# NF4 decoding on eight cores: scales spread by TensorE, a later gather, later places of y, SiLU and multiply

## The edit

The scales of the first seven units (gate and up) are no longer loaded already repeated over the partitions (128 KB a unit): eight rows of them (56 KB) and an 8 x 128 matrix of ones (4 KB) are loaded, and four products of TensorE write the repeated scales to the PSUM banks 2 to 5, from which VectorE reads them. The other seven units' scales are one transfer behind group 4, the down scales one transfer as before. The gather of the adapter weight waits until group 1 has landed. TensorE runs 32 products whose result is not used between the arrival of x and the wait for the gather. The copy of y moves from place (3, 3) to (4, 1), SiLU and multiply of the first batches to later places. In loop turn 1 the last three steps of group 0 stand ahead of the first steps of group 1.

```diff
@@ -39,7 +39,10 @@
 BLOCKS = UNIT // P
 PAIR_TILES = MT // 2
 DN_SHARE = BLOCKS // 2 * P
-SC_CHUNKS = ((0, 1), (1, 4), (4, 9), (9, 14), (14, 21))
+SC_ROWS = 8
+SC_BANKS = (2, 3, 4, 5)
+SPREAD_UNITS = 2 * len(SC_BANKS) - 1
+SC_CHUNKS = ((SPREAD_UNITS, GU_UNITS), (GU_UNITS, UNITS))
 
 GROUPS = 1 + (UNITS - 1) // 2
 LAST = GROUPS - 1
@@ -64,13 +67,13 @@
 READ_LAST = I32
 FRONT, BACK = 4, 3
 SLOTS = GROUPS + 1
-SILU_AT = {(4, 1): 0, (4, 2): 1, (5, 1): 2, (6, 0): 3, (7, 0): 4, (8, 0): 5, (9, 0): 6, (9, 1): 7}
-MUL_AT = {(4, 3): 0, (5, 1): 1, (5, 3): 2, (6, 2): 3, (7, 2): 4, (8, 2): 5, (9, 2): 6, (9, FRONT): 7}
+SILU_AT = {(5, 0): 0, (5, 2): 1, (6, 0): 2, (6, 3): 3, (7, 1): 4, (8, 0): 5, (9, 0): 6, (9, 1): 7}
+MUL_AT = {(5, 2): 0, (5, FRONT): 1, (6, 2): 2, (7, 1): 3, (7, 3): 4, (8, 2): 5, (9, 2): 6, (9, FRONT): 7}
 ADD_AT = {(10, 1): 0, (11, 2): 1}
-Y_AT = (3, 3)
+Y_AT = (4, 1)
 
 QUADS = -(-FT // 4)
-WAIT_FOR_Q, WAIT_FOR_QI = 10, 9
+WAIT_FOR_COND, WAIT_FOR_Q, WAIT_FOR_QI = 32, 10, 9
 HALF = H // 2
 
 
@@ -86,7 +89,7 @@
     return (u + 1) // 2
 
 
-def build(nc, first, x_t, cond_w, nf_q, sc_gu, sc_dn, w1_g, w1_u, w1_d, lora_a, lora_b, lora_ad, lora_bd, wq_gu, wq_dn, rows,
+def build(nc, first, x_t, cond_w, nf_q, sc_rows, spread, sc_gu, sc_dn, w1_g, w1_u, w1_d, lora_a, lora_b, lora_ad, lora_bd, wq_gu, wq_dn, rows,
           ident, out):
     with ExitStack() as ctx:
         top = [-(-nc.sbuf_base // 64) * 64]
@@ -132,6 +135,7 @@
 
         r_gu = region(GU_UNITS * 2 * P * 4)
         scale_gu = at("scale_gu", r_gu, [P, GU_UNITS * 2 * P], F32)
+        scale_rows = at("scale_rows", r_gu, [SC_ROWS, SPREAD_UNITS * 2 * P], F32)
         wqg = at("wqg", r_gu, [P, HK, 2 * I1], F32)
         wqd = at("wqd", r_gu + HK * 2 * I1 * 4, [P, IK, H], F32)
         assert HK * 2 * I1 + IK * H <= GU_UNITS * 2 * P
@@ -158,6 +162,7 @@
         ht = own("ht", [P, MT, S], F32, MT * S * 4)
         x1t = own("x1t", [P, HK, S], F32, HK * S * 4)
         ident_f = own("ident_f", [P, P], F32, P * 4)
+        spread_f = own("spread_f", [SC_ROWS, P], F32, P * 4)
         lane = own("lane", [P, 1], I32, 32)
         index = own("index", [P, 4], I32, 32)
         assert top[0] <= nc.sbuf_usable_end, (top[0], nc.sbuf_usable_end)
@@ -180,6 +185,7 @@
         first_in = [sem(f"first_in{i}") for i in range(2)]
         q_in = [sem(f"q_in{i}") for i in range(RING)]
         scale_in = [sem(f"scale_in{i}") for i in range(len(SC_CHUNKS))]
+        scale_rows_in, spread_in, pe_scale = (sem(n) for n in ("scale_rows_in", "spread_in", "pe_scale"))
         cond_in, a_in, b_in, ad_in, bd_in = (sem(n) for n in ("cond_in", "a_in", "b_in", "ad_in", "bd_in"))
         w1_in = [sem(f"w1_in{k}") for k in range(HK)]
         w1d_in, wq_in, rows_in = (sem(n) for n in ("w1d_in", "wq_in", "rows_in"))
@@ -223,6 +229,9 @@
             g = group_of(u)
             return ring[:, place(g, (u - first_unit(g)) * UNIT, (u - first_unit(g) + 1) * UNIT)]
 
+        def scale_psum(g):
+            return ps[:, SC_BANKS[g], 0:len(h_batch(g)) * 2 * P]
+
         def h_batch(j):
             return [u for u in units_of(j) if u < GU_UNITS]
 
@@ -242,7 +251,7 @@
                 a, b = SC_CHUNKS[i]
                 if a < GU_UNITS:
                     n = slice(a * 2 * P, b * 2 * P)
-                    sp.dma_start(scale_gu[:, n], sc_gu[:, n]).then_inc(scale_in[i], 16)
+                    sp.dma_start(scale_gu[:, n], sc_gu).then_inc(scale_in[i], 16)
                 else:
                     n = slice((a - GU_UNITS) * DN_SHARE, (b - GU_UNITS) * DN_SHARE)
                     sp.dma_start(scale_dn[:, n], sc_dn[:, n]).then_inc(scale_in[i], 16)
@@ -262,24 +271,23 @@
 
             sp.dma_start(ring.bitcast(I32)[:, 0:HEAD + half(0)], first).then_inc(first_in[0], 16)
             sp.dma_start(code(0, 1, I32), nf_q[0][:, half(0):2 * half(0)]).then_inc(first_in[1], 16)
+            sp.dma_start(spread_f[:], spread).then_inc(spread_in, 16)
+            sp.dma_start(scale_rows[:], sc_rows).then_inc(scale_rows_in, 16)
             load_q(1)
-            load_scales(0)
             load_q(2)
             sp.dma_start(xt[:], x_t.rearrange("k p s -> p k s")).then_inc(x_in, 16)
-            load_scales(1)
             load_q(3)
-            load_scales(2)
             load_q(4)
+            load_scales(0)
             load_q(5)
             sp.dma_start(ident_f[:], ident).then_inc(ident_in, 16)
-            load_scales(3)
             load_w1g(0)
             load_q(6)
             sp.wait_ge(pe_y, 1)
             load_w1u(0)
             load_q(7)
             load_q(8)
-            load_scales(4)
+            load_scales(1)
             load_q(9)
             load_w1g(1)
             load_w1u(1)
@@ -311,6 +319,7 @@
 
             pool.iota(lane[:], pattern=[[0, 1]], base=0, channel_multiplier=1).then_inc(lane_done, 1)
             pool.wait_ge(index_done, 4)
+            pool.wait_ge(q_in[1], 16)
             gather(cond_f[:], cond_w, 0, cond_in)
             pool.wait_ge(pe_y, 1)
             gather(a_f[:], lora_a, 1, a_in)
@@ -353,9 +362,11 @@
                                         ).then_inc(y_done, 1)
                     if (g, i) in SILU_AT:
                         silu_h(SILU_AT[g, i])
+                    if g == 1 and i < BACK:
+                        step(1, FRONT + i, 0)
                     if g < GROUPS:
                         step(0, i, g)
-                    if g >= 1 and i < BACK:
+                    if g >= 2 and i < BACK:
                         step(1, FRONT + i, g - 1)
 
             act_.wait_ge(pe_t, 1)
@@ -400,7 +411,10 @@
                     if u == a:
                         dve.wait_ge(scale_in[i], 16)
                 dve.wait_ge(step_done[h][len(CHAIN) - 1], g + 1)
-                if u < GU_UNITS:
+                if u < SPREAD_UNITS:
+                    dve.wait_ge(pe_scale, g + 1)
+                    scale = scale_psum(g)[:, (u - first_unit(g)) * 2 * P:(u - first_unit(g) + 1) * 2 * P]
+                elif u < GU_UNITS:
                     scale = scale_gu[:, u * 2 * P:(u + 1) * 2 * P]
                 else:
                     scale = scale_dn[:, (u - GU_UNITS) * DN_SHARE:(u - GU_UNITS + 1) * DN_SHARE]
@@ -439,11 +453,13 @@
                         h_mul(MUL_AT[g, i])
                     if (g, i) in ADD_AT:
                         add_x(ADD_AT[g, i])
+                    if g == 1 and i < BACK:
+                        step(0, FRONT + i, 0)
                     if g < GROUPS and i < FRONT:
                         step(1, i, g)
                     if g >= 2 and i == 1:
                         weights(g - 2, 1)
-                    if g >= 1 and i < BACK:
+                    if g >= 2 and i < BACK:
                         step(0, FRONT + i, g - 1)
                 if g >= 1:
                     weights(g - 1, 0)
@@ -534,8 +550,16 @@
                     elif n == BLOCKS - 1:
                         mm.then_inc(pe_unit, 1)
 
+            pe.wait_ge(spread_in, 16)
+            pe.wait_ge(scale_rows_in, 16)
+            for g in range(len(SC_BANKS)):
+                us = h_batch(g)
+                pe.matmul(scale_psum(g), spread_f[:], scale_rows[:, us[0] * 2 * P:(us[-1] + 1) * 2 * P],
+                          start=True, stop=True).then_inc(pe_scale, 1)
+            pe.wait_ge(x_in, 16)
+            for _ in range(WAIT_FOR_COND):
+                pe.matmul(ps[:, Y_BANK, 0:S], xt[:, 0, :], xt[:, 1, :], start=True, stop=True)
             pe.wait_ge(cond_in, 16)
-            pe.wait_ge(x_in, 16)
             for o in range(HK):
                 for k in range(HK):
                     mm = pe.matmul(ps[:, Y_BANK, o * S:(o + 1) * S], cond_f[:, k * H + o * P:k * H + (o + 1) * P],
@@ -691,7 +715,8 @@
     dn_q = dn_q.reshape(P, DN_UNITS, BLOCKS // 2, 2, P).transpose(1, 0, 3, 2, 4).reshape(DN_UNITS, P, UNIT)
     nf_q = np.concatenate([gu_q, dn_q])
     gu_s = np.stack([hidden_rows(v[n].reshape(M0, 8)) for n in ("L0_ffn_gate_absmax", "L0_ffn_up_absmax")], axis=1)
-    sc_gu = np.repeat(gu_s.transpose(3, 0, 1, 2).reshape(8, -1), 16, axis=0)
+    gu_s = gu_s.transpose(3, 0, 1, 2).reshape(SC_ROWS, -1)
+    sc_gu = np.repeat(gu_s[:, SPREAD_UNITS * 2 * P:], P // SC_ROWS, axis=0)
     dn_s = v["L0_ffn_down_absmax"].reshape(HK, P, PAIR_TILES, 4).transpose(3, 0, 2, 1)
     sc_dn = np.repeat(dn_s.reshape(4, -1), 32, axis=0)
 
@@ -713,6 +738,8 @@
         "cond_w": v["L0_cond_weight"].transpose(0, 2, 1).reshape(-1, HK, P, 8, HK, 16).transpose(0, 2, 1, 4, 3, 5
                                                                                               ).reshape(-1, HK * H),
         "nf_q": nf_q,
+        "sc_rows": gu_s[:, :SPREAD_UNITS * 2 * P],
+        "spread": np.repeat(np.eye(SC_ROWS, dtype=np.float32), P // SC_ROWS, axis=1),
         "sc_gu": sc_gu,
         "sc_dn": sc_dn,
         "w1_g": np.pad(v["L1_cond_W_gate"].T, ((0, 0), (0, FPAD - F1))).reshape(HK, P, FPAD),
```

## What the kernel has to compute

```python
x = x + _L0_ffn_ref(_L0_cond_ref(x, L0_cond_weight, itok_B_3_7), gate_q, gate_absmax, up_q, up_absmax, down_q, down_absmax)
x = x + _L1_ffn_ref(_L1_cond_ref(x, W_gate, ..., lora_indices, 0), w_gate, s_wgate, w_up, ..., inv_inter)

# x (8, 128, 512) f32; one adapter index for each batch row
_L0_cond_ref:  y = einsum('bsi,boi->bso', x, weight[adapter_ids])          # weight (8, 512, 512)
_L0_ffn_ref:   W = NF4_CODE[q].reshape(-1, 64) * absmax[:, None]           # gate, up (1792, 512), down (512, 1792), q int32
               h = silu(y @ Wg.T) * (y @ Wu.T);  return h @ Wd.T
_L1_cond_ref:  gate/up = x @ W.T + 0.5 * (x @ A.T) @ B.T                    # F = 1376, LoRA rank 16, chosen per row
               act = silu(gate) * up;  return act @ W_down.T + 0.5 * (act @ A_down.T) @ B_down.T
_L1_ffn_ref:   x in bf16, smoothed, rounded to 8-bit steps per row; gate, up (256), silu, clip, rounded again; down
```

## Baseline

| | us |
|---|---|
| median of 3 (lowest to highest) | 150.06 (150.02 to 150.21) |
| the profiled execution's own time | 150.14 |
| its span on the slowest core, core 2 (all cores) | 148.4 (145.1 to 148.4) |
| busy: TensorE, VectorE, ScalarE | 109.7, 89.2, 80.1 |
| SyncE's transfers and the gathers, 8 to 75 us from the start | 290 to 364 GB/s |
| gather of the adapter weight: issue, issue to landing | 4.51, 11.3 |
| w1g and w1u loads, issue to landing (median) | 23.9, 24.5 |
| y on TensorE: start, busy | 19.29, 6.23 |

### Its profile

One profiled execution on the slowest core, in us unless ns is written; L12 is line 12 of the kernel. 1 busy time (PEld: TensorE's weight loads), 2 busy tenths in 40 slices (PEclk: granted clock), 3 DMA queues, 4 the chain that ended last, 5 costly groups with the idle time before them and its releaser, 6 DMA issues.

```text
span 148.4 us, 1781 instructions; the slowest of 8 cores (145.1 to 148.4 us)
## 1 busy us (share of the span) xinstructions
PE 109.7 (74%) x716; PEld 96.9 (65%) x716; DVE 89.2 (60%) x149; ACT 80.1 (54%) x98; POOL 14.2 (10%) x16
## 2 busy tenths in 40 slices
PE   0000078089986868686769999999999999998882
PEld 0000088089985858575669999999999735466762
DVE  0646695999289999999969946006910400019152
ACT  3649697985799999999999910000002100031210
POOL 0300000850000000000000000594000000000000
PEclk9999999758988888888867888888888888888887
DMA  5999999999999999999999995000000000000002
GB/s 129 285 314 316 322 291 307 343 348 324 322 335 377 321 330 352 333 323 314 303 278 314 267 240 231 11 0 4 0 0 0 4 0 0 0 0 0 0 0 71
DMA packets 8087, 28.61 MB, mean 193 GB/s; under 512 B 640, under 2 KB 1680, under 8 KB 7568
## 3 DMA queue, kind: packets, MB, share of 16 engines
q1 hardware_dynamic: 7696, 26.62, 55.6%
q0 software_dynamic: 384, 1.89, 4.1%
HBM read 28.25 MB, written 0.26 MB: 192 GB/s over the span
## 4 chain that ended last, share of the span: by engine, by line
PE 49%; DVE 25%; DMA 13%; ACT 7%; SPq 3%; issue 1%; DVEq 0%
PE ps L549 16%; DVE ring L394 13%; DMA ring<-in_nf_q 13%; PE ps L530 10%; PE ps L609 8%; DVE ring L409 8%; ACT ring L339 6%; PE ps L515 5%; PE ps L602 2%; PE ps L651 2%; PE ps L636 2%; PE ps L566 2%; DVE ht L417 1%; SPq L245 1%; PE ps L644 1%
## 5 line engine op out<-in xcount | busy, mean ns | idle before, releaser
L339 ACT ACTIVATE ring<-ring 128x1024 f32<-128x1024 f32 (+4 forms) x77 | 72.0, 1011 | 7.4 <-DMA ring<-in_nf_q 5.2
L394 DVE TENSOR_SCALAR ring<-ring 128x1024 f32<-128x1024 f32 (+4 forms) x77 | 48.0, 669 | 10.8 <-DMA ring<-in_nf_q 7.5
L515 PE MATMUL ps<-yt,ring 128*128 128x128 f32 x224 | 32.8, 314 | 12.4 <-DVE ring L409 7.8
L515 PEld LDWEIGHTS ps<-yt,ring 128*128 128x128 f32 x224 | 30.9, 224 | 14.3 <-DVE ring L409 9.5
L541 PE MATMUL ps<-xt,cond_f 128*128 128x128 f32 x32 | 6.2, 384 | 19.3 <-DMA xt<-in_x_t 19.3
L549 PE MATMUL ps<-x1t,w1g 128*128 128x128 f32 x88 | 19.6, 309 | 0.0
L549 PE MATMUL ps<-x1t,w1u 128*128 128x128 f32 x88 | 19.4, 308 | 0.0
L530 PE MATMUL ps<-ht,ring 128*128 128x128 f32 x112 | 17.1, 325 | 2.2 <-DVE ring L409 1.6
L541 PEld LDWEIGHTS ps<-xt,cond_f 128*128 128x128 f32 x32 | 6.1, 296 | 19.3 <-issue 19.3
L530 PEld LDWEIGHTS ps<-ht,ring 128*128 128x128 f32 x112 | 16.4, 237 | 2.6 <-DVE ring L409 1.8
L409 DVE SCALAR_TENSOR_TENSOR ring<-ring,scale_gu 128x1024 f32<-128x1024 int32 (+1 forms) x15 | 17.2, 1146 | 0.0
(11 more groups left out here) (55 smaller groups left out, 70.9 us busy)
## 6 DMA issues: line engine op xcount, KB each, us to landing
ring<-in_nf_q SPq DMA_DIRECT2D x10, 1024.0 KB, 22.1
w1g<-in_w_g SPq DMA_DIRECT2D x4, 704.0 KB, 23.9
w1u<-in_w_u SPq DMA_DIRECT2D x4, 704.0 KB, 24.5
w1d<-in_w_d SPq DMA_DIRECT2D x2, 1280.0 KB, 24.7
scale_dn<-in_sc_dn SPq DMA_DIRECT2D x1, 1792.0 KB, 27.0
scale_gu<-in_sc_gu SPq DMA_DIRECT2D x2, 640.0 KB, 20.2
consts<-in_rows SPq DMA_DIRECT2D x1, 1152.0 KB, 17.0
wqg<-in_wq_gu SPq DMA_DIRECT2D x1, 1024.0 KB, 17.4
```

What stands on the lines that cost most here:

```text
L339: act_.activation(code(g, h, written), code(g, h, read), ACT.Copy, scale=a, bias=b).then_inc(step_done[h][k], 1)
L394: dve.tensor_scalar(code(g, h, written), code(g, h, read), a, b, ALU.mult, ALU.add).then_inc(step_done[h][k], 1)
L515: mm = pe.matmul(ps[:, GU_BANKS[j], (slot + g) * P:(slot + g + 1) * P], w[:, (2 * k + g) * P:(2 * k + g + 1) * P], yt[:, k, :], start=(k = ...
```

## Timing with the edit

The kernel now needs 3.1% less time.

| | before | changed |
|---|---|---|
| median of 10 runs, us | 150.25 | 145.81 (145.45 to 146.08) |
| ratio of the changed kernel to before | | 0.9694, 95% interval 0.9669 to 0.9719 |
| span of the slowest core, us | 148.4 | 143.7 |
| busy: TensorE, VectorE, ScalarE, us | 109.7, 89.2, 80.1 | 121.9, 89.2, 79.9 |

What follows compares the result with a forecast made beforehand. Bound first by transfers at about 320 GB/s, then by VectorE and ScalarE decoding, which sets the end. Sum: -1.7 - 2.8 + 0.3 = -4.2 us, giving 145.9 us, range 144.4 to 148.3.

Steps and rivals of the forecast that it cites:

- The stop behind the second SiLU: VectorE's 3.19 us stop behind ScalarE's wait for TensorE goes with later places of y, SiLU and multiply; 2.8 us expected.
- Scales from PSUM: VectorE's reading of scales from PSUM costs perhaps 0.3 us over the units behind group 3.
- Group 3 sooner: 0.46 MB less ahead of group 3, 1.5 us at 320 GB/s, taken as 1.7 us: group 3 at about 22.2 us.
- The gather's delay: The delayed adapter-weight gather still lands ahead of group 3; no term of its own in the sum.
- y: y ready on TensorE at about 27 us, its ScalarE copy near 31 us, against 29.57 us before.
- the way to a slower kernel: Gather and added products end y at about 34 us, ScalarE stands 3 us, lower TensorE clock: 150.8 us; slower 0.08.
- The tail hands it on: TensorE's chain hands all of the -4.2 us to the end, as w1 loads land well ahead of use.

## Looking back

### Why the prediction was right, and which of its steps missed

The time forecast was 145.9 us; 145.81 us was measured, 4.44 us below before. The main cause is that the decoding on VectorE and ScalarE, whose end TensorE waits for, ends 4.7 us sooner: TensorE's product of unit 15, the second unit of down rows, starts at 70.70 us instead of 75.36 us, and the rest takes 73.0 us in both. Two things make it up: a stop of both engines in the middle of the decoding is gone (2.88 us), and the steps of group 3 start sooner (1.78 us).

- **The stop behind the second SiLU: right.** Before, ScalarE waited 1.76 us for TensorE ahead of the second SiLU, and VectorE then stood 3.19 us for ScalarE. I said that later places of y, SiLU and multiply end this stop, worth 2.8 us. From the start of group 3 to the product of unit 15 the time fell from 51.49 to 48.61 us, 2.88 us. With the new places alone, and TensorE idle for 7.8 us before its first gate product, a core took 48.68 us. With the old places on that same chip VectorE stood 2.7 to 4.1 us on all eight cores. So it is the places, and not a higher granted clock at the start of the gate products.
- **Scales from PSUM: no cost.** I put 0.3 us on VectorE's reading the scales from PSUM. This term was mis-sized. One multiply takes 1.21 us with scales from PSUM and 1.22 us from SBUF. The Trainium skill ("VectorE: DVE Perf Modes", "The perf-mode tier table") has `tensor_tensor` on fp32 at the same single rate from SBUF and from PSUM. This multiply is another instruction, `scalar_tensor_tensor` with an int32 input, and its trace shows the same of it:

```profile
L423 DVE SCALAR_TENSOR_TENSOR ring<-ring,ps x8: 679/1211/1217, 13.7 to 37.3; 128x1024 f32<-128x1024 int32 x6, 128x512 f32<-128x512 int32 x2
L423 DVE SCALAR_TENSOR_TENSOR ring<-ring,scale_gu x7: 1211/1218/1219, 41.4 to 62.4; 128x1024 f32<-128x1024 int32 x7
```

(group, xcount: shortest/median/longest ns, first and last start, forms.)

- **Group 3 sooner: the size came out by luck, the reason was wrong.** I forecast 1.7 us from 0.46 MB less ahead of group 3, and said that the gather of the adapter weight would still land ahead of it, which left the gather's delay no part in the sum. Measured: 1.78 us, from 23.87 to 22.09 us. But what sets this start in the changed kernel is not the arrival of group 3: ScalarE runs without a wait from the arrival of group 1. Two waits went, for group 2 (1.21 us) and for group 3 (0.96 us); 0.60 us more came from one step of group 0 that now runs ahead of group 1's arrival (read from the trace, as no run takes the new order alone); and 0.99 us was lost, as group 1 arrived at 10.49 us instead of 9.50 us. The forecast had neither of the last two.
- **The gather's delay: a needed part, taken as neutral.** Issued at 11.36 us, the gather takes 12.9 us and lands at 24.3 us, behind the start of group 3. With scales spread and the gather at once, all cores waited for group 2, 1.96 us in the mean, and group 3 started at 24.3 us. With the gather delayed and the scales loaded as before, all cores waited 2.5 us (mean) for group 3, it started at 24.0 us, and the kernel took 141.01 us, where the changed one took 138.42 us on the same chip. Only with both did it start at 22.0 us. The step that failed took one wait for data out of three and priced it by its bytes; behind it stood the wait for group 2, which would have eaten most of the gain had the gather stayed. The Trainium skill ("DMA: Bandwidth & Descriptors", "Issuing engines are not separate DMA queues") says that transfers of all issuing engines share 16 engines and interleave; the trace agrees, as the gather on GpSimd's queue delayed group 2 on SyncE's by at least the 1.96 us.
- **Group 1 later: a cost left out.** Two small loads, 60 KB together, are issued ahead of group 1. On each of two other chips kernels with these loads got group 1 about 0.5 us later than kernels without them (10.34 against 9.86 us, and 10.35 against 9.83 us, means of eight cores). As the decoding runs from that arrival without a wait, this goes into the time. Whether the small loads could stand behind group 1 was not tried.
- **y: missed.** I expected it ready near 27 us; it was at 30.48 us, 0.14 us ahead of its copy. The gather landed only at 24.3 us, and the 32 added products (64 records, 9.4 us from the arrival of x at 16.9 us) held TensorE until 26 us; y's own products then took 4.44 us. Without the added products they began sooner but took 5.57 us, y was ready at 29.9 us (mean of eight cores; 29.4 and 29.9 us with them on two chips), and the decoding took 60.22 us from group 1, as with them (60.21). They brought the decoding nothing. I had named as the way to a slower kernel that y would end late and ScalarE stand at its copy; on a third chip this began: one core's copy waited 0.43 us, and on the slowest core the chain that ended last ran over the added products.
- **The tail hands it on: right on this chip, by a margin that I had not priced.** The last weights of the quantised block pass GpSimd and VectorE before VectorE can multiply `act_t`, the second block's activation. VectorE was idle for 6.5 us ahead of that multiply on the slowest core, before and after, so the shift went through whole. On a chip with a faster granted clock (0.93 to 0.98) that path was the end on six of eight cores, the slowest among them: with the new places alone the stop was gone and the time the same, 142.36 against 142.18 us.

### What to carry to other kernels

When several waits for data stand in a row, take all of them down the list before pricing one: removing the last (fewer bytes ahead of it) is worth only what the wait before it allows, and a large transfer on another queue belongs to that list. Once the waits are gone, everything hangs on the first arrival, so price also what the change puts ahead of it. Place work that needs another engine's product by when the product is done, in the steps of the engine that waits; and give filler products a bound by the event that they fill up to, as the work behind them begins only when they end. Before a shift is handed on to the end, look for a second chain, here the end of the transfers, and read its margin.

### What the runs showed of the hardware

Delaying the 1 MB gather did not bring group 1, whose load was in flight when the gather was issued, sooner: on one chip it came at 10.55 us with the gather at once and 10.38 us with it delayed (means of eight cores). The gather issued at 4.3 us cost the transfer behind the one in flight, not that one: all cores waited for group 2, 1.96 us in the mean. Two loads of 4 and 56 KB ahead of group 1 made it come 0.5 us later on each of two chips. The granted clock of TensorE for the same kernel was 0.84 on one chip and 0.93 on another, where the kernel took 145.81 and 138.42 us. On the first, the slowest core's TensorE ran at 0.81 from 86 to 128 us, busy throughout; on the second, all eight cores were at 1.00 from 106 to 121 us, as busy.
